# Weighted sums of attention issued in two halves, with a maxima unit between them

### What does this kernel compute?

```python
scores = jnp.einsum('bhqd,bhkd->bhqk', q, k) / jnp.sqrt(jnp.float32(dh))
attn = jax.nn.softmax(scores, axis=-1)
x = jnp.einsum('bhqk,bhkd->bhqd', attn, v)
```

### Which lines change?

In tiles with three units the order of pieces is another, and the weighted sums are issued as two blocks of 256 columns ("v") with a maxima unit between them. The semaphore is raised after the second block only. Tiles with two units keep the whole block "V".

```diff
             if kind != "loop":
                 return "ssssV"
-            return "sMsMssVM" if j in (0, 2, 3, 5, 7, 8, 10, 12) else "ssMsVsM"
+            return "sssMvsMvM" if j in (0, 2, 3, 5, 7, 8, 10, 12) else "ssMsVsM"
...
-            def weigh(l, step, j, u):
+            def weigh(l, step, j, u, q0=0, q1=QB):
 
                 pe.wait_ge(exp_done, four + l * EXP_LAYER + HG * (step + 1))
                 rows = KROWS[j]
                 for h in range(HG):
-                    last = nc.tensor.matmul(ps[32 * h:32 * h + 32, ACC, :], VG[u][0:rows, j, h, :],
-                                            PR[p_slot(u, j, h // 2)][0:rows, h % 2, :],
-                                            start=(j == 0), stop=(j == KT - 1), tile_position=(0, 32 * h))
-                last.then_inc(pv_done, 1)
+                    last = nc.tensor.matmul(ps[32 * h:32 * h + 32, ACC, q0:q1], VG[u][0:rows, j, h, :],
+                                            PR[p_slot(u, j, h // 2)][0:rows, h % 2, q0:q1],
+                                            start=(j == 0), stop=(j == KT - 1 and q1 == QB), tile_position=(0, 32 * h))
+                if q1 == QB:
+                    last.then_inc(pv_done, 1)
...
-                    h = 0
+                    h = halves = 0
...
+                        elif what == "v":
+                            q0 = halves * (QB // 2)
+                            if j > 0:
+                                weigh(l, step - 1, j - 1, u, q0, q0 + QB // 2)
+                            elif follows:
+                                weigh(l, step - 1, KT - 1, 1 - u, q0, q0 + QB // 2)
+                            halves += 1
```

### Where does the old version spend its time?

One profiled execution on the slowest core, in us unless ns is written; L12 is line 12 of the kernel. 1 busy time (PEld: TensorE's weight loads), 2 busy tenths in 40 slices (PEclk: granted clock), 3 DMA queues, 4 the chain that ended last, 5 costly groups with the idle time before them and its releaser, 6 DMA issues.

```text
span 2290.6 us, 37583 instructions
## 1 busy us (share of the span) xinstructions
PE 1947.1 (85%) x13100; PEld 1167.6 (51%) x13100; DVE 1598.8 (70%) x2299; ACT 1190.3 (52%) x2211; POOL 446.9 (20%) x399
## 2 busy tenths in 40 slices
PE   7768989888898979998889898889888699888880
PEld 3443433333333368886543333333333699888880
DVE  7775777878887056556878878887860666688882
ACT  5105666777777822222057767776777212344440
POOL 0500000000000005552200000000000205355545
PEclk9757899999999879998679999999999799999995
DMA  4885000000000080000200000000002204111113
GB/s 160 225 100 73 10 8 15 8 15 8 15 8 1 1 114 19 28 0 9 86 8 15 8 15 8 15 8 15 8 2 69 100 1 157 60 46 46 46 37 114
DMA packets 68030, 96.44 MB, mean 42 GB/s; under 512 B 9887, under 2 KB 47655, under 8 KB 67783
## 3 DMA queue, kind: packets, MB, share of 16 engines
q1 hardware_dynamic: 64838, 86.39, 15.7%
q0 software_dynamic: 3072, 8.39, 1.1%
HBM read 66.74 MB, written 33.31 MB: 44 GB/s over the span
## 4 chain that ended last, share of the span: by engine, by line
PE 56%; DVE 16%; issue 13%; POOL 6%; ACT 4%; DMA 2%; SPq 2%; DVEq 0%; POOLq 0%; ACTq 0%
PE ps L673 17%; PE ps L709 12%; PE ps L647 8%; DVE MXC L1431 8%; PE ps L808 4%; PE ps L809 4%; PE ps L810 4%; DVE VHH L1668 3%; POOL HL L1275 3%; ACT PR L1011 3%; DVE M L1470 2%; PE ps L638 2%; PE ps L662 2%; SPq L450 2%; DMA KSTK<-k_parts 1%
## 5 line engine op out<-in xcount | busy, mean ns | idle before, releaser
L1011 ACT ACTIVATE PR<-ps 128x512 f32<-128x512 f32 (+1 forms) x1664 | 877.8, 613 | 336.8 <-PE ps L709 336.6
L1431 DVE TENSOR_REDUCE MXC<-ps 128x2 f32<-128x800 f32 (+1 forms) x896 | 842.9, 988 | 161.6 <-PE ps L647 158.5
L647 PE MATMUL ps<-KSTK,QST 48*128 48x400 f32 (+1 forms) x1792 | 410.3, 415 | 112.9 <-DVE MXC L1431 112.6
L709 PE MATMUL ps<-QST,KSTK 50*128 50x512 f32 (+1 forms) x1664 | 483.5, 429 | 13.8 <-DMA QST<-NM 6.7
L673 PE MATMUL ps<-PR,VG 128*32 128x512 f32 (+1 forms) x3328 | 466.8, 634 | 11.9 <-ACT PR L1011 9.6
L647 PEld LDWEIGHTS ps<-KSTK,QST 48*128 48x128 f32 x1792 | 197.7, 190 | 407.8 <-DVE MXC L1431 359.6
L709 PEld LDWEIGHTS ps<-QST,KSTK 50*128 50x128 f32 (+1 forms) x1664 | 228.2, 189 | 202.3 <-ACT PR L1011 164.1
L1212 POOL COPY VG<-V 128x768 f32 (+1 forms) x64 | 32.0, 529 | 855.7 <-PE ps L673 855.7
L808 PE MATMUL ps<-VXH,VWH 128*128 128x256 f32 x624 | 177.7, 285 | 9.3 <-DVE VHF L1663 5.0
L809 PE MATMUL ps<-VXL,VWH 128*128 128x256 f32 x624 | 178.5, 286 | 0.0
L810 PE MATMUL ps<-VXH,VWL 128*128 128x256 f32 x624 | 178.3, 286 | 0.0
(11 more groups left out here) (187 smaller groups left out, 2623.2 us busy)
## 6 DMA issues: line engine op xcount, KB each, us to landing
QST<-q_parts SPq DMA_DIRECT2D x192, 64.0 KB, 2.1
RES<-in_w SPq DMA_DIRECT2D x24, 512.0 KB, 10.0
q_parts<-PARTS SPq DMA_DIRECT2D x16, 512.0 KB, 3.8
k_parts<-PARTS SPq DMA_DIRECT2D x16, 401.0 KB, 3.0
x_by_slot<-in_zeros SPq DMA_DIRECT2D x1, 5888.0 KB, 90.3
XROWS<-x_by_slot SPq DMA_DIRECT2D x23, 256.0 KB, 2.7
y_by_slot<-YROWS SPq DMA_DIRECT2D x23, 256.0 KB, 2.1
KSTK<-k_parts SPq DMA_DIRECT2D x6, 800.5 KB
```

The lines of the kernel that those rows point to most:

```text
L647: last = nc.tensor.matmul(ps[:, bank + odd_head, 0:w], QST[row:row + NSTACK, kq * (HG // 2) + h, 128 * qt:128 * qt + 128], KSTK[row:row + ...
L709: nc.tensor.matmul(ps[0:KROWS[j], score_bank(tail, c), :], KSTK[row:row + NSTACK + 2, head, 128 * j:128 * j + KROWS[j]], QST[row:row + NST ...
L1011: nc.scalar.activation(PR[p_slot(u, j, h // 2)][0:rows, h % 2, :], ps[0:rows, score_bank(tail, HG * j + h), :], ACT.Exp, scale=DH ** -0.5) ...
L1431: nc.vector.reduce_max(MXC[:, :, pair, ch], ps[:, bank:bank + 2, 0:MAXCOLS[ch][1]], AX.X).then_inc(row_taken, 1)
```

### How long did it take before?

| | |
|---|---|
| median of 3 runs | 2310.83 us (2294.68 to 2321.73) |
| profiled execution | 2292.39 us |
| its span | 2290.6 us |
| TensorE busy | 1947.1 us (85%) |
| VectorE busy | 1598.8 us (70%) |
| ScalarE busy | 1190.3 us (52%) |
| reductions of the maxima units | 896, 842.9 us |
| matmuls of the weighted sums | 3328, 466.8 us |

### What did the forecast say?

A ring between TensorE and VectorE, with two pairs of banks, was taken to set the tiles' pace. Gains of 28 x (0.75 + 0.5) = 35 us, cut to 25 us, gave 2286 us, range 2252 to 2325 us at 8 in 10.

### Did it help?

Run time went up by 2.2%.

The kernel became slower: 2357.67 us (median of 4 runs, 2347.37 to 2363.62) against 2305.86 us (4 runs, 2294.68 to 2321.73), a ratio of 1.0215 with a 95% interval of 1.0141 to 1.0289. The granted clock is the share of its full clock that TensorE was allowed: 1.00 is 2.4 GHz, 0.50 is 1.2 GHz.

A forecast was written before the change was run, and what follows sets the result against it.

The forecast's parts named there:

- VectorE idles 0.36 us behind the block in a three-unit tile, and a unit between the halves closes this gap: Three-unit tiles, both attention layers: halving the 1.00 us block lets a unit start inside it, removing most of VectorE's 0.36 us gap.
- where 0.25 was forecast: Three tiles of an iteration that follow a three-unit tile: net gain of 0.25 us each.
- A three-unit tile behind a two-unit tile gains 0.1 us: Five tiles of an iteration that follow a two-unit tile: net gain of 0.1 us each.
- the sum: Both attention layers: 28 iterations x (0.75 + 0.5) = 35 us gained, cut to 25 us for reciprocals and divisions.
- The halves add 0.15 to 0.2 us of TensorE to a tile, within its slack: Three-unit tiles: a second fill and drain of TensorE costs 0.15 to 0.2 us, nearly all its slack there.
- The third score, at the head of the tile, comes late because of ScalarE: Three-unit tile after a two-unit tile: ScalarE's 0.53 us exponential makes the third score late, and the first unit with it.
- The gap of the two-unit tile stays: Two-unit tiles, whose block stays whole: VectorE's gap there is not removed; no size given.
- The way to the other side: Rewritten tiles: 0.7 us halves and late third score add 0.1 us each, 22 us in all, 2333 us; slower by over 1% 0.20.

### Why was the prediction wrong?

The forecast was 2286 us, a small gain; the kernel took 2357.67 us, 2.15% more than before. The main cause is TensorE's granted clock. In the two profiled runs, 67 us apart, about 46 us are lost by stretches at half clock, most of them near the head of the attention iterations (in the second layer's loop 13.7 us long instead of 3.4), and about 21 us by iterations that are 0.7 to 0.8 us longer at full clock. By the medians of the runs, 52 us apart, it is about 31 and 21.

The new pieces in tiles 0, 2 and 3 bring the longer stretches. With the change in those three tiles alone the kernel took 2360.58 us (ratio 1.0235), a loss as large as that of the whole change, although its iterations at full clock took 37.94 to 38.02 us, as before. With the change undone in them and kept in the other five it took 2308.38 us (ratio 1.0049).

Step by step, where a pair is a two-unit tile with the three-unit tile behind it, and a unit is one of the maxima units that VectorE reduces:

- *VectorE idles 0.36 us behind the block in a three-unit tile, and a unit between the halves closes this gap.* Right: it is gone, VectorE reduces three units there without a gap. In a three-unit tile behind another one this was a real gain. A two-unit tile with two three-unit tiles behind it takes 8.52 us against 8.56 before; taking off the pair at its head, 5.75 and 5.41 us, leaves 2.77 us for the last tile instead of 3.14. That is 0.37 us, where 0.25 was forecast.
- *A three-unit tile behind a two-unit tile gains 0.1 us.* This step of the sum failed, in its sign: the pair went from 5.41 to 5.75 us. The gap that was closed did not set the pair's time. Before, TensorE waits once in the pair, 0.67 us, for the reduction of the first unit behind a whole block, and then works without a wait to the end of the pair. Halves in the old order keep that wait of 0.67 us and take 5.74 us; the new order with a whole block took 5.46 us. So the halves are the cost, as work of TensorE on the path that sets the time. Five such pairs and three tiles of the kind above make 5 x 0.34 - 3 x 0.37 = 0.6 us an iteration, near the 0.7 to 0.8 measured.
- *The halves add 0.15 to 0.2 us of TensorE to a tile, within its slack.* Too small, and the slack was read as free. Half, unit and half take 1.51 us in the old order where block and unit took 1.29, and TensorE's work in the pair goes from 4.75 to 5.07 us. Its slack, the 0.67 us wait, lies ahead of the block, so nothing added behind it is hidden. In the changed kernel that work is 5.47 us, and the one wait left is 0.28 us.
- *The third score, at the head of the tile, comes late because of ScalarE.* Right: TensorE waits 0.28 us for it. But with that score moved behind the first unit the pair took 5.62 us, 5.55 of it TensorE's work, so it was worth 0.13 of the 0.34 us; and with the new order and whole blocks the same wait of 0.27 us left the pair at 5.46 us.
- *The gap of the two-unit tile stays.* VectorE's gap behind that tile's block grew, from 0.37 to 0.52 us.
- *The way to the other side: a half costs 0.7 us, a tile 0.1 us more, 2333 us.* A half took 0.57 us up to the next piece, within what the forecast itself had assumed. That its 22 us are close to the 21 us measured at full clock is luck: the loss came through the pieces around the halves, and the larger part through the clock.
- *What the sum left out:* the clock. It took every duration from stretches at a granted clock of 1.00. The kernel before already had stretches at 0.50 near the head of iterations, where three of the eight rewritten tiles lie, but no term stood for what new pieces there do to them. This missing term is the 46 of 67 us.

What in those tiles lengthens a stretch is open. Halves are not needed for it: with the new order and whole blocks in all eight tiles there are stretches of 13.7 and 17.1 us. Halves in those tiles do not suffice: with the third score behind the first unit and the halves kept, the stretches in the second layer's loop are 3.4 us (in the first layer's 13.7 to 30.7). Nor are those three tiles all that counts: whole blocks in the new order there ran at a mean clock of 0.883 to 0.916 with the same in the other five tiles, at 0.836 to 0.862 with halves in the other five, and halves in the old order in all eight at 0.832 to 0.842. The pieces alone do not decide it either: in one run of the changed kernel iterations of the same pieces took 38.51 us without a stretch and 44.59 us with one. Whether the moment at which an iteration starts decides it was not tested, and single pieces of those tiles were not varied one by one.

### What carries over to other kernels?

A gap of an engine next to a long instruction is worth closing only if the path that sets the pace runs through it: ask which wait on that path ends last, and whether the engine that is to fill the gap has time in its own order. An engine's idle share does not answer this: look where its wait stands. Here TensorE's 0.67 us stood ahead of the block, so the 0.32 us of work that halves added behind it made the pair longer by as much. And where the granted clock falls at fixed places of a kernel before, count a change of the pieces in just those places as a risk of its own, try it there separately, and compare times only beside the clocks of the runs.

### What did the runs show that was not expected?

TensorE stayed at half clock while the profile shows it busy throughout: 13.00 of 13.00 us at a clock of 0.50 in the changed kernel, and 63.07 of 63.37 us at a mean of 0.51 with the new order and whole blocks in tiles 0, 2 and 3 and halves in the other five. Ahead of the fall at 1406 us it had been busy 2.73 of 3.00 us, and its longest wait there was 0.21 us. The same pieces passed without a fall in the iteration that starts at 1321.30 us (13.23 of 13.50 us busy at 1.00).

The Trainium skill, "TensorE: Matmul & The Clock Gate", section "What's actually happening", says that a monitor sets the clock by how busy the engine has been, with a lower level as the default and activity releasing it. The two levels are those of the rows, 0.50 and 1.00; but in these rows the engine stays at the lower one through 13.00 us in which the profile counts it busy, so the profile's busy time does not tell when the clock comes back.

One and the same kernel also varies with the clock: the kernel before took 2282.16 us at a mean clock of 0.910 and 2343.17 us at 0.880, 2.7% apart, more than this change moved the median.
